# Cross-attention in a decoder layer: early projections one pair later, row maxima by two products, and the rounding of rotated queries and keys on GpSimd

## Chip, cores and metric

One core of a Trainium2 chip. The metric is the device time of one execution in microseconds, the median over several runs. Instruction times come from one profiled execution and are told from the start of its span.

## What is computed

A decoder layer on x of 16 x 64 tokens with 256 channels: self-attention with 16 heads over the 64 tokens of a batch row, then cross-attention, then a mixture of experts. Each part is added to x and followed by a layer norm. The change touches cross-attention, which works on a batch row as 64 channels by 256 positions, with 8 heads of 8 channels:

```python
q = split_heads(_proj(x, Wq, bq))
k = split_heads(_proj(c, Wk, bk))
v = split_heads(_proj(c, Wv, bv))
q = _apply_rotary(q_emb, q)
k = _apply_rotary(k_emb, k)
scores = jnp.einsum('bhtc,bhsc->bhts', q, k) / math.sqrt(K_CH)
p_attn = jax.nn.softmax(scores, axis=-1)
out = jnp.einsum('bhts,bhsc->bhtc', p_attn, v)
```

## The kernel before

The order of all work is written out by hand, one program per engine, and joined by semaphores. Batch rows are taken in 8 pairs. `all_steps` runs self-attention steps `a_step(n)` for the pairs first. In step n a pair's scores are computed (line 1057), the pair before is transposed and multiplied with the values (1069, 1107), and the pair before that is projected out, added and normalised (1084, DVE 798 to 776, GpSimd 441 to 462). Between the last self-attention steps stands `x_early(i)`, i from 0 to 4 behind `a_step(i + 2)`, which prepares the first two pairs for cross-attention.

For each pair, preparation goes through five engines. TensorE projects queries and keys (`projection`, 1154). DVE or ScalarE adds the bias and applies the rotation's factors (`rotate` 823, `biased` 661). GpSimd sums the two parts (`rotated` 475). A high part, rounded to fp32r, is written by ScalarE (`high_part` 619), and GpSimd subtracts it for the low part (`low_part` 479). SyncE then writes both to scratch memory (399) and reads them back, spread over the partitions, into the slots of `qs` and `kmx`: `load_q` three times from scratch (371) and once zeros (373), `load_k` six times (379). That is a block of ten loads per pair.

Cross-attention proper is `x_step(m)`, m from -1 to 16, one batch row a step, eight tiles t in each. TensorE computes first scores of row m + 1 (1249) of which DVE takes the negated maximum per head (834). After the eighth tile `maxima_rows` (1123) turns these maxima from columns into rows by products with an identity matrix. ScalarE copies them from PSUM to `mrow` (`evac_m` 613), and SyncE puts them by DMA into four partitions of the row's query slot (`max_rows` 384). The second scores of the row (1261) are then computed with the maximum already subtracted; their first tile waits for that DMA (`wait_mrow`). It stands at t = 6 of the row's step. ScalarE takes the exponential (633), TensorE multiplies with the values (1135).

SyncE issues in odd step m: the maxima of row m, then the ten loads of pair (m + 3) / 2. In even step m: the maxima of row m, then the write to scratch of pair (m + 4) / 2. So an even row's maxima are queued behind a block of loads. ScalarE's two `high_part` copies stand at t = 0 and 1 of even steps, among the exponentials. GpSimd has in odd steps `spread_values` and `rotated`, in even ones `low_part`, `split_weights` (538 to 540, for the experts) and `norm_factors`.

Of the kernel before, what the change touches and what calls it, by code (L numbers as in the profile page):

```python
# [27 lines left out]
F32 = mybir.dt.float32  # L28
F32R = mybir.dt.float32r
# [17 lines left out]
def done(n):  # L47
    return n + 1
# [27 lines left out]
def build(nc, I, out):  # L76
# [8 lines left out]
    with ctx:  # L85
        def sb(name, shape, dt=F32):
            return ctx.enter_context(nc.sbuf_tensor("b_" + name, shape, dt))
# [38 lines left out]
        ident_r = sb("ident_r", [P, P], F32R)  # L126
        mrow = sb("mrow", [XH // 2, 2, 2, D], F32R)

# [128 lines left out]
        def wait_mrow(eng, b):  # L257

            eng.wait_ge(x_mrow[b % NSLOT], 16 * (b // NSLOT + 1))

# [68 lines left out]
        def _(sp):  # L329
# [27 lines left out]
            for e in range(2):  # L357
                sp.dma_start(kmx[59 + 4 * e:68 + 4 * e:8, :, :, e, :].rearrange("p s g q -> p (s g) q").bitcast(F32),
                             mrow[0:2, 0, 0, :].rearrange("p (o q) -> p o q", o=1).to_broadcast((2, 2 * NSLOT, D)).bitcast(F32)).then_inc(x_consts, 16)
            sp.wait_ge(zeroed, 2)  # L360
# [21 lines left out]
            def max_rows(b):  # L382
                sp.wait_ge(x_mte, done(b))
                sp.dma_start(qs[59:72:4, b % NSLOT].rearrange("p g q -> p (g q)").bitcast(F32),
                             mrow[:, b % 2].rearrange("p g q -> p (g q)").bitcast(F32)).then_inc(x_mrow[b % NSLOT], 16)

# [38 lines left out]
        def _(pool):  # L425
# [51 lines left out]
            def low_part(n, w):  # L477
                pool.wait_ge(x_hi, done(2 * n + w))
                g.tensor_tensor(hilo[:, n % 2, LOW[w]], roped[:, w], hilo[:, n % 2, HIGH[w]].bitcast(F32),
                                ALU.subtract).then_inc(x_lo, 1)  # L480

            def x_early(i):
                if i < 4:
                    rotated(i // 2, i % 2)
                if i:
                    low_part((i - 1) // 2, (i - 1) % 2)

# [87 lines left out]
        def _(sc):  # L575
# [32 lines left out]
            def evac_m(b):  # L608

                sc.wait_ge(x_mt, done(b))  # L610
                if b >= 2:
                    wait_mrow(sc, b - 2)
                a.copy(mrow[:, b % 2].rearrange("p g q -> p (g q)"), bank[0:XH // 2, b % 2, :]).then_inc(x_mte, 1)

            def high_part(n, w):
                sc.wait_ge(x_roped, done(2 * n + w))
                if n >= 2:
                    sc.wait_ge(x_scr, 16 * (n - 1))
                a.copy(hilo[:, n % 2, HIGH[w]], roped[:, w]).then_inc(x_hi, 1)

            def x_early(i):
                if i:
                    high_part((i - 1) // 2, (i - 1) % 2)

            def x_step(m, k):
                for t in range(8):
# [14 lines left out]
                    if t == 4 and k % 2 == 0 and valid(k, m, -4):  # L641
                        transposed_values(pair_of(m, k, -4), h_bank(m))
                    if m >= 0 and t in (0, 1) and k % 2 == 0 and valid(k, m, 4):
                        high_part(pair_of(m, k, 4), t)
                    if m >= -1 and t in (4, 5) and k % 2 and valid(k, m, 5):
# [115 lines left out]
        def _(ve):  # L761
# [6 lines left out]
            link(v.memset(wait_here[:], 1.0))  # L768
            v.tensor_copy(mrow[0:2, 0, 0, :], wait_here[0:2].to_broadcast((2, D)))
            v.memset(kmx[:].bitcast(F32), 0.0).then_inc(kmx_zero, 1)  # L770
# [43 lines left out]
            def x_early(i):  # L814
                if i in (0, 2):
                    rotate(i // 2, 0, 6)
                    rotate(i // 2, 1, 5)
# [206 lines left out]
        def _(pe):  # L1024
# [21 lines left out]
            def a_step(n, k):  # L1046
# [25 lines left out]
                if valid(k, n, -1, NPAIR):  # L1072
                    pe.wait_ge(a_on, done(n - 1))
                    wait_free(pe, a_ot, n - 1, 1)
                    if n in (3, 5):
                        pe.wait_ge(x_rope[1], done((n - 3) // 2))
                    for c in range(2):
                        last = nc.tensor.transpose(bank[:, 5, P * c:P * c + P], on[:, w, c].rearrange("p h d -> p (h d)"), K("ident"))
                    last.then_inc(a_t, 1)
# [31 lines left out]
            def maxima_rows(b):  # L1111
                pe.wait_ge(x_max, done(8 * b + 7))
                wait_free(pe, x_mte, b, 1)
                if b % 2:
                    if valid(b, b, -3):
                        pe.wait_ge(x_on, done(b - 3))
                elif valid(b, b, 4):
                    pe.wait_ge(x_rope[0], done(pair_of(b, b, 4)))
                else:
                    pe.wait_ge(x_hlo, done(pair_of(b, b, -10)))  # L1120
                for gr in range(2):
                    for c in range(2):
                        last = mm(bank[0:XH // 2, b % 2, D * gr + P * c:D * gr + P * c + P], nmax[:, b % 2, c, 4 * gr:4 * gr + 4], ident_r[:],
                                  start=True, stop=True, skip_group_check=True)
                last.then_inc(x_mt, 1)
# [13 lines left out]
            def x_early(i):  # L1139
                if i in (0, 2):  # L1140
                    n = i // 2
# [356 lines left out]
```

## Time and profile before

| | us |
|---|---|
| median of 3 runs | 285.5 (285.34 to 285.99) |
| profiled execution | 285.8 |
| its span | 284.0 |
| TensorE, products | 271.9 busy (96%) |
| DVE | 202.5 (71%) |
| ScalarE | 156.4 (55%) |
| GpSimd | 148.5 (52%) |

The granted TensorE clock is 0.999 of full speed over the span. Self-attention takes the time to about 65 us, cross-attention to about 196 us, the experts the rest. Ends of TensorE's products are modelled, so its busy share includes latency; where it waits is better read from the chain and the waits. Issue times of DMAs on SyncE's queue are the time for which the queue is held, not the transfer.

### The profile page before, as it was taken

The page shows a single profiled execution, that of the slowest core. Times are in us where ns is not written, and L with a number is a line of the kernel's source. Part 1 is how long each engine was busy: PE and PEld are TensorE (multiplying, and loading weights), DVE is VectorE, ACT ScalarE, POOL GpSimd, SP SyncE. Part 2 cuts the span into 40 slices and gives each one's busy share as a digit, 9 for nine tenths or more (in the row PEclk, how much of TensorE's full clock was granted, in tenths as well). Part 3 has the DMA queues.
Part 4 walks back from the last instruction along what each step waited for, and adds up shares of the span by engine and source line. Part 5 has one row for each costly group of instructions (what it writes and reads, how often), then busy time and mean ns, then how long its engine had stood idle before and what let it go on. Part 6 is the DMA issues. An engine that isn't in the chain of part 4 may idle for free.

```text
span 284.0 us, 6502 instructions
## 1 busy us (share of the span) xinstructions
PE 271.9 (96%) x2386; PEld 188.2 (66%) x2386; DVE 202.5 (71%) x443; ACT 156.4 (55%) x325; POOL 148.5 (52%) x238
## 2 busy tenths in 40 slices
PE   8999979999999999999999999999999999999991
PEld 7437867777665555555555545555778888888991
DVE  6646867866888797989988998553776464677454
ACT  1125837572458787879788777675634313232321
POOL 8069267763696464687868739501721193122004
PEclk9999999999999999999999999999999999999999
DMA  6992940144123242414132300000422004122102
GB/s 208 333 164 56 313 167 3 76 123 162 52 87 123 82 128 80 129 79 130 75 116 91 112 26 5 1 2 2 150 74 74 3 0 143 48 74 74 39 0 74
DMA packets 19618, 26.11 MB, mean 92 GB/s; under 512 B 3300, under 2 KB 13844, under 8 KB 19588
## 3 DMA queue, kind: packets, MB, share of 16 engines
q1 hardware_dynamic: 19588, 25.71, 28.7%
q8 instruction: 19, 0.31, 0.4%
q14 instruction: 11, 0.09, 0.1%
HBM read 20.11 MB, written 5.42 MB: 90 GB/s over the span
## 4 chain that ended last, share of the span: by engine, by line
PE 74%; DVE 7%; POOL 6%; issue 5%; ACT 3%; SPq 3%; DMA 1%; POOLq 0%; ACTq 0%; DVEq 0%
PE bank L1135 10%; PE bank L1307 8%; PE bank L1372 7%; PE bank L1249 7%; PE bank L1317 7%; PE bank L1261 6%; PE bank L1040 5%; PE bank L1107 3%; PE bank L1154 3%; PE bank L1057 2%; PE bank L1093 2%; PE bank L1069 2%; PE bank L1029 2%; PE bank L1200 2%; SPq L379 2%
## 5 line engine op out<-in xcount | busy, mean ns | idle before, releaser
L834 DVE TENSOR_REDUCE b_nmax<-bank 128x2 fp32r<-128x512 f32 x128 | 82.0, 684 | 14.2 <-PE bank L1249 13.6
L633 ACT ACTIVATE b_px<-bank 128x512 f32<-128x512 f32 x128 | 71.9, 595 | 27.6 <-PE bank L1261 26.8
L1261 PE MATMUL bank<-b_qs,b_kmx 64*128 64x256 f32 x256 | 51.2, 318 | 1.0 <-DMA b_qs<-b_mrow 0.6
L1249 PE MATMUL bank<-b_kmx,b_qs 64*128 64x512 f32 x128 | 48.3, 450 | 0.2
L1135 PE MATMUL bank<-b_px,b_vst 128*32 128x256 f32 x512 | 40.9, 391 | 0.0
L1261 PEld LDWEIGHTS bank<-b_qs,b_kmx 64*128 64x128 f32 x256 | 32.8, 185 | 6.9 <-ACT b_px L633 3.7
L1249 PEld LDWEIGHTS bank<-b_kmx,b_qs 64*128 64x128 f32 x128 | 23.0, 184 | 16.2 <-issue 7.7
L1372 PE MATMUL bank<-b_w_hi,b_kmx 128*128 128x256 f32 x144 | 26.7, 284 | 0.0
L718 ACT CAST b_kmx<-b_hilo 128x512 fp32r<-128x512 f32 (+1 forms) x20 | 11.5, 577 | 25.8 <-DVE b_hilo L911 25.8
L441 POOL TENSOR_TENSOR b_xst<-b_mv,b_half 128x1 f32<-128x1 f32 x16 | 3.4, 212 | 41.0 <-DVE b_mv L776 41.0
L1307 PE MATMUL bank<-b_hT,b_w_hi 128*128 128x512 f32 (+1 forms) x80 | 23.8, 381 | 0.0
L1317 PE MATMUL bank<-b_hT,b_w_hi 128*128 128x512 f32 (+1 forms) x80 | 23.5, 378 | 0.0
L1372 PEld LDWEIGHTS bank<-b_w_hi,b_kmx 128*128 128x128 f32 x144 | 22.6, 189 | 1.1 <-issue 0.2
L916 DVE TENSOR_TENSOR b_kmx<-b_hilo,b_kmx 128x512 fp32r<-128x512 f32 (+1 forms) x20 | 12.8, 638 | 12.4 <-ACT b_kmx L718 12.4
L449 POOL TENSOR_TENSOR a_km<-a_KT,b_con 128x512 f32<-128x512 f32 x16 | 16.2, 1039 | 7.8 <-DVE a_KT L811 7.5
L1372 PE MATMUL bank<-b_w_lo,b_kmx 128*128 128x256 f32 x72 | 20.2, 281 | 0.0
L903 DVE TENSOR_TENSOR b_hilo<-b_hilo,b_cx 128x512 f32<-128x512 f32 (+1 forms) x18 | 11.4, 631 | 12.4 <-ACT b_hilo L698 12.3
L441 POOL TENSOR_TENSOR b_frstd<-b_fmv,b_half 128x1 f32<-128x1 f32 x8 | 1.7, 218 | 34.7 <-DVE b_fmv L962 34.7
L698 ACT ACTIVATE b_hilo<-bank 128x512 f32<-128x512 f32 (+1 forms) x18 | 9.8, 547 | 14.6 <-PE bank L1307 14.5
L473 POOL TENSOR_TENSOR b_rope<-b_rope,b_con 128x512 f32<-128x512 f32 x6 | 7.6, 1275 | 17.7 <-ACT b_rope L661 17.7
L540 POOL TENSOR_TENSOR b_w_lo<-w_raw,b_w_hi 128x768 fp32r<-128x768 f32 x9 | 16.5, 1833 | 0.7
L1317 PEld LDWEIGHTS bank<-b_hT,b_w_hi 128*128 128x128 f32 x80 | 14.3, 190 | 3.3 <-issue 0.8
(149 smaller groups left out, 572.6 us busy)
## 6 DMA issues: line engine op xcount, KB each, us to landing
xscr<-b_hilo SPq DMA_DIRECT2D x8, 512.0 KB, 2.6
b_cx<-wrows SPq DMA_DIRECT2D x16, 256.0 KB, 3.2
b_qs<-xscr SPq DMA_DIRECT2D x24, 128.0 KB, 2.7
b_kmx<-xscr SPq DMA_DIRECT2D x48, 64.0 KB, 2.5
w_raw<-in_wgu SPq DMA_DIRECT2D x9, 256.0 KB, 4.1
w_raw<-in_wdn SPq DMA_DIRECT2D x9, 128.0 KB, 4.3
a_xT<-in_xT SPq DMA_DIRECT2D x2, 512.0 KB, 5.1
b_x<-in_x SPq DMA_DIRECT2D x1, 1024.0 KB, 11.0
```

The costliest lines, as they stand in the source:

```text
L449: g.tensor_tensor(km[:, n % 2, gr], KT[:, gr, (n + 2) * P:(n + 3) * P].rearrange("p (o t) -> p o t", o=1).to_broadcast((P, 4, P)), K("head ...
L540: g.tensor_tensor(w_lo[:, e], raw, w_hi[:, e].bitcast(F32), ALU.subtract).then_inc(f_wlo, 1)
L633: a.activation(px[:, tb // 4, S2_HEAD[tb % 4]].rearrange("p c q -> p (c q)"), bank[:, 5 + tb % 2, :], ACT.Exp, scale=float(XD) ** -0.5).th ...
L834: v.tensor_reduce(nmax[:, (k + 1) % 2, c, 4 * gr + 2 * hp:4 * gr + 2 * hp + 2], bank[:, s1_bank(8 * (m + 1) + t), :].rearrange("p (h k) -> ...
L916: v.tensor_tensor(act_r(i, 1)[:, 0:nt], act[:, i % 2, 0:nt], act_r(i, 0)[:, 0:nt].bitcast(F32), ALU.subtract).then_inc(f_alo, 1)
L1040: last = mm(bank[:, p0_bank(n), :], wqkv[:, w, c, P * gr:P * gr + P], xT[:, c, 512 * hf:512 * hf + 512], start=c == 0, stop=c == 1)
L1135: last = mm(bank[XROW * j:XROW * j + XROW, 7, 0:D], vst[:, n % 2, c, b % 2, at:at + XROW], px[:, gr, j, c, :], start=gr == 0 and c == 0, s ...
L1249: mm(bank[:, s1_bank(8 * b + t), :], qs[r, b % NSLOT, gr, P * c:P * c + P], kmx[r, b % NSLOT, gr].rearrange("p e k -> p (e k)"), start=Tru ...
L1261: last = mm(bank[:, 5 + tb % 2, D * c:D * c + D], kmx[r, s, gr, j % 2, P * c:P * c + P], qs[r, s, gr, :], start=True, stop=True, skip_grou ...
L1307: last = mm(bank[:, GATE, 0:nt], w[:, e, c * F:c * F + F], hT[:, hp, c, t], start=c == 0 and n == 0, stop=c == 1 and n == 2)
L1317: last = mm(bank[:, UP, 0:nt], w[:, e, (2 + c) * F:(2 + c) * F + F], hT[:, hp, c, t], start=c == 0 and n == 0, stop=c == 1 and n == 2)
L1372: last = mm(acc(tt), act_r(i, ap)[:, P * t:P * t + P], w[:, e, 4 * F:WE], start=ei == 0 and ACC[tt][1] == 0 and n == 0, stop=last_expert a ...
```

## The change

It has three parts. First, TensorE, DVE and GpSimd do the early projections of pairs 0 and 1 at i = 1 and 3, behind `a_step(3)` and `a_step(5)`, where they stood at i = 0 and 2. Both halves of a pair (queries and keys) are then summed together, and rounded and subtracted together at i = 2 and 4.

Second, `maxima_rows` makes two products of 128x8 with 128 columns, where it made four of 128x4. The result is 8 rows of 256, where it was 4 rows of 512. `mrow` and ScalarE's copy take that shape. The four target partitions hold two groups of heads side by side, so SyncE now issues two DMAs of 4 rows x 256 where it issued one of 4 x 512, and the semaphore counts to 32.

Third, from pair 2 on the high part is rounded by GpSimd, directly ahead of its subtraction; ScalarE's copies at t = 0 and 1 are gone, and the wait for the scratch write two pairs back moves to GpSimd. Pairs 0 and 1 stay on ScalarE.

```diff
-        mrow = sb("mrow", [XH // 2, 2, 2, D], F32R)
+        mrow = sb("mrow", [XH, 2, D], F32R)
...
-            eng.wait_ge(x_mrow[b % NSLOT], 16 * (b // NSLOT + 1))
+            eng.wait_ge(x_mrow[b % NSLOT], 32 * (b // NSLOT + 1))
...
-                sp.dma_start(qs[59:72:4, b % NSLOT].rearrange("p g q -> p (g q)").bitcast(F32),
-                             mrow[:, b % 2].rearrange("p g q -> p (g q)").bitcast(F32)).then_inc(x_mrow[b % NSLOT], 16)
+                for gr in range(2):
+                    sp.dma_start(qs[59:72:4, b % NSLOT, gr].bitcast(F32),
+                                 mrow[4 * gr:4 * gr + 4, b % 2].bitcast(F32)).then_inc(x_mrow[b % NSLOT], 16)
...
             def low_part(n, w):
-                pool.wait_ge(x_hi, done(2 * n + w))
+                if n < 2:
+                    pool.wait_ge(x_hi, done(2 * n + w))
+                else:
+                    pool.wait_ge(x_scr, 16 * (n - 1))
+                    pool.wait_ge(x_roped, done(2 * n + w))
+                    link(g.tensor_copy(hilo[:, n % 2, HIGH[w]], roped[:, w]))
...
             def x_early(i):
-                if i < 4:
-                    rotated(i // 2, i % 2)
-                if i:
-                    low_part((i - 1) // 2, (i - 1) % 2)
+                for w in range(2):
+                    if i in (1, 3):
+                        rotated(i // 2, w)
+                    if i in (2, 4):
+                        low_part(i // 2 - 1, w)
...
-                a.copy(mrow[:, b % 2].rearrange("p g q -> p (g q)"), bank[0:XH // 2, b % 2, :]).then_inc(x_mte, 1)
+                a.copy(mrow[:, b % 2], bank[0:XH, b % 2, 0:D]).then_inc(x_mte, 1)
...
-                if n >= 2:
-                    sc.wait_ge(x_scr, 16 * (n - 1))
...
-                if i:
-                    high_part((i - 1) // 2, (i - 1) % 2)
+                if i in (2, 4):
+                    high_part(i // 2 - 1, 0)
+                    high_part(i // 2 - 1, 1)
...
-                    if m >= 0 and t in (0, 1) and k % 2 == 0 and valid(k, m, 4):
-                        high_part(pair_of(m, k, 4), t)
...
-                if i in (0, 2):
+                if i in (1, 3):
                     rotate(i // 2, 0, 6)
                     rotate(i // 2, 1, 5)
...
-                    if n in (3, 5):
-                        pe.wait_ge(x_rope[1], done((n - 3) // 2))
+                    if n in (4, 6):
+                        pe.wait_ge(x_rope[1], done((n - 4) // 2))
...
-                for gr in range(2):
-                    for c in range(2):
-                        last = mm(bank[0:XH // 2, b % 2, D * gr + P * c:D * gr + P * c + P], nmax[:, b % 2, c, 4 * gr:4 * gr + 4], ident_r[:],
-                                  start=True, stop=True, skip_group_check=True)
+                for c in range(2):
+                    last = mm(bank[0:XH, b % 2, P * c:P * c + P], nmax[:, b % 2, c, :], ident_r[:],
+                              start=True, stop=True, skip_group_check=True)
...
-                if i in (0, 2):
+                if i in (1, 3):
                     n = i // 2
```

## Rows read from the trace of the kernel before

**Rows 1.** The page: the chain that ended last, shares by engine.

```profile
PE 74%; DVE 7%; POOL 6%; issue 5%; ACT 3%; SPq 3%; DMA 1%; POOLq 0%; ACTq 0%; DVEq 0%
```

**Rows 2.** Waits, whole span: who waited for whom, us, times, longest.

```profile
POOL b_hilo L479 <- ACT b_hilo L619: 3.3, 5, 0.7
...
PE bank L1261 <- DMA b_qs<-b_mrow: 0.6, 1, 0.6
```

**Rows 3.** Start and us: chain at 36 us, and GpSimd's row from the timeline.

```profile
36.11 1.51 issue
37.62 1.10 PE bank L1154 x14
...
36.96 0.55 POOL L462 TENSOR_SCALAR b_x<-b_ysum,b_xst 128x256 f32<-128x256 f32 x1
```

**Rows 4.** The chain in cross-attention, around the maxima products of row 4.

```profile
103.26 0.33 PE bank L1123 x4
103.59 0.32 PE bank L1249
```

**Rows 5.** Instructions by line and shape: busy us, mean ns, idle before.

```profile
L613 ACT CAST b_mrow<-bank 4x512 fp32r<-4x512 f32 x16 | 9.1, 570 | 1.7 <-PE bank L1123 1.7
L619 ACT CAST b_hilo<-b_roped 128x256 fp32r<-128x256 f32 x16 | 6.4, 403 | 0.8 <-POOL b_roped L475 0.7
L668 ACT COPY b_pvs<-bank 128x256 f32<-128x256 f32 x16 | 6.0, 377 | 0.9 <-PE bank L1135 0.9
L568 POOL CAST b_qs<-b_x 128x256 fp32r<-128x256 f32 x4 | 2.1, 528 | 0.0
L547 POOL CAST b_rw_r<-b_rw 128x256 fp32r<-128x256 f32 x1 | 0.4, 400 | 0.0
```

**Rows 6.** Timeline of SyncE's queue, 80 to 163 us: start, us held, line.

```profile
80.79 0.33 SPq L399 DMA_DIRECT2D xscr<-b_hilo  x1
83.41 2.56 SPq L371 DMA_DIRECT2D b_qs<-xscr  x3
90.84 0.64 SPq L384 DMA_DIRECT2D b_qs<-b_mrow  x1
101.00 3.78 SPq L379 DMA_DIRECT2D b_kmx<-xscr  x6
104.83 0.64 SPq L384 DMA_DIRECT2D b_qs<-b_mrow  x1
114.56 3.78 SPq L379 DMA_DIRECT2D b_kmx<-xscr  x6
118.95 0.64 SPq L384 DMA_DIRECT2D b_qs<-b_mrow  x1
148.69 0.64 SPq L384 DMA_DIRECT2D b_qs<-b_mrow  x1
155.43 0.64 SPq L384 DMA_DIRECT2D b_qs<-b_mrow  x1
158.82 4.57 SPq L379 DMA_DIRECT2D b_kmx<-xscr  x6
```

**Rows 7.** The chain: row 12's maxima DMA, from issue to landing.

```profile
163.44 1.88 DMA b_qs<-b_mrow
```

**Rows 8.** Timeline of TensorE: first second scores of rows 2, 4, 6, 10, 11, 12.

```profile
93.22 0.50 PE L1261 MATMUL bank<-b_qs,b_kmx 64*128 64x256 f32 x2
107.42 0.61 PE L1261 MATMUL bank<-b_qs,b_kmx 64*128 64x256 f32 x3
121.72 0.39 PE L1261 MATMUL bank<-b_qs,b_kmx 64*128 64x256 f32 x1
151.04 0.50 PE L1261 MATMUL bank<-b_qs,b_kmx 64*128 64x256 f32 x2
157.43 0.61 PE L1261 MATMUL bank<-b_qs,b_kmx 64*128 64x256 f32 x3
165.36 0.51 PE L1261 MATMUL bank<-b_qs,b_kmx 64*128 64x256 f32 x4 [0.57 <-DMA b_qs<-b_mrow]
```

More of the change, by code:

```diff
@@ L358, in _ @@
                 sp.dma_start(kmx[59 + 4 * e:68 + 4 * e:8, :, :, e, :].rearrange("p s g q -> p (s g) q").bitcast(F32),
-                             mrow[0:2, 0, 0, :].rearrange("p (o q) -> p o q", o=1).to_broadcast((2, 2 * NSLOT, D)).bitcast(F32)).then_inc(x_consts, 16)
+                             mrow[0:2, 0, :].rearrange("p (o q) -> p o q", o=1).to_broadcast((2, 2 * NSLOT, D)).bitcast(F32)).then_inc(x_consts, 16)
             sp.wait_ge(zeroed, 2)
@@ L768, in _ @@
             link(v.memset(wait_here[:], 1.0))
-            v.tensor_copy(mrow[0:2, 0, 0, :], wait_here[0:2].to_broadcast((2, D)))
+            v.tensor_copy(mrow[0:2, 0, :], wait_here[0:2].to_broadcast((2, D)))
             v.memset(kmx[:].bitcast(F32), 0.0).then_inc(kmx_zero, 1)
```

## Prediction

> **What bounds the kernel now.** I first read by engine what the last chain consists of: TensorE holds 74% of it [rows 1]. So a saving on another engine counts only where TensorE waits for it, and the question for each edit is what TensorE waits for next. The waits by engine come second: in the whole run TensorE waits once for a DMA that brings the maxima into the queries' rows, 0.6 us, and GpSimd waits 3.3 us for ScalarE's rounding [rows 2]. Third, the chain in order of time. It has one plain hole in self-attention: 1.51 us from 36.11 on, in which TensorE waits for the first pair's normalised tokens; GpSimd finishes them at 37.51 (36.96 and 0.55), and the projections of that pair start at 37.62 [rows 3]. In cross-attention the chain is nearly all TensorE, with four maxima products in 0.33 us per batch row and scores right behind [rows 4]. Fourth, and for this change the most useful, SyncE's queue beside the times at which TensorE starts the second scores of a batch row (line 1261), because these need that row's maxima in the tile of queries [rows 6, 8].
>
> **Early projections one pair later.** It removes the wait for the first normalised pair, 1.51 us [rows 3]: one pair later these tokens are old. The products themselves (1.10 us in the row) are moved, not removed, and the DVE work behind them (four operations) moves along, so the delay which they bring to the next step of self-attention comes once per projection as before. Each queue that it is moved past: GpSimd now does both sums of a pair in one place and both subtractions two places on, at the place where the last of them stood before, so the pair's write to scratch memory moves by no more than one operation (about 0.7 us) against the rest, and the 1.5 us gained come off too. What is due next is the first scores of cross-attention, which need pair 0's loads; that pair's write now no longer stands behind the second pair's sum, so I expect these loads in time. I cost it at nothing; if the cover were gone it would be that 0.7 us. Gain: 1.5 us.
>
> **Maxima by two products.** On TensorE the four products take 0.33 us [rows 4], so two save 0.165 us, at 16 rows 2.6 us at most, where TensorE is what is waited for. On ScalarE the copy of 4x512 takes 570 ns; the copy of 8x256 is like the 128x256 copy of line 668, 377 ns: 0.19 us less [rows 5]. On SyncE it adds one issue per batch row. Such an issue holds the queue 0.64 to 0.65 us with its gap [rows 6]. That lands in two ways.
> In rows whose maxima are ready when SyncE is free, the later half arrives 0.65 - 0.165 - 0.19 = 0.3 us later, or 0.45 where ScalarE came to its copy late for reasons of its own and only the 0.19 counts.
> In an even row SyncE comes from a block of ten loads that it began behind the odd row's maxima. Both rows' extra issues then stand ahead: the odd one moves the loads, the even one the landing. That is 2 x 0.65 less 0.165 and 0.19: 0.95 us later, or 1.1 where ScalarE was late.
> Whether it costs anything is the slack: start of the second scores, less start of the DMA and 1.88 us of landing [rows 7]. [rows 6, 7, 8] give
> row 2: 93.22 - 90.84 - 1.88 = 0.50
> row 4: 107.42 - 104.83 - 1.88 = 0.71
> row 6: 121.72 - 118.95 - 1.88 = 0.89
> row 10: 151.04 - 148.69 - 1.88 = 0.47
> row 11: 157.43 - 155.43 - 1.88 = 0.12
> row 12: 165.36 - 163.44 - 1.88 = 0.04.
> Row 8 repeats row 6, and row 13 repeats row 11. Rows 0, 14 and 15 and the other odd rows lose nothing. In rows 4, 10 and 12 the maxima DMA is issued as soon as the loads end (101.00 + 3.78 = 104.78, issue at 104.83; 158.82 + 4.57 = 163.39, issue at 163.44); in row 6 the loads end at 114.56 + 3.78 = 118.34, 0.61 before the issue, so of the 0.95 only 0.3 remain [rows 6, 7].
> So row 4 costs 0.95 - 0.71 = 0.2, row 10 1.1 - 0.47 = 0.6, row 12 1.1 - 0.04 = 1.1 (row 11's own 0.3 lies inside it), row 13 0.45 - 0.12 = 0.35. Rows 6 and 8 keep a gain, bounded by TensorE's two savings (0.33) plus what ScalarE gives (below) and by the slack, 0.89 - 0.3: 0.6 each. The last two rows gain 0.2 together. Costs 2.25, gains 1.4: it costs 0.85 us without row 2.
>
> **GpSimd rounds.** ScalarE loses twelve casts of 403 ns [rows 5], two in each of six even steps, which stand between its exponentials. Bounds: all 0.8 us of a step, or nothing; I take 0.4, since ScalarE is behind TensorE only around those exponentials. It counts in rows 6 and 8 (used above); in rows 2, 4 and 10 the landing of the maxima hides it. On GpSimd the cast of 128x256 is 400 or 528 ns in the rows at hand [rows 5], plus some 0.08 us for its own link: 1.0 to 1.2 us per pair, against the wait of 0.66 us for ScalarE that goes away (3.3 us in five pairs [rows 2]). From pair 3 on that is at most 0.5 us and it is covered: the write is issued early in the even step, its loads late in the odd one.
> Pair 2 is the exception. There GpSimd did not wait for ScalarE, so the full 1.06 us comes on top, the write moves from 80.79, and with it the loads, which began at 83.41 because they waited for that write [rows 6]. Loads 1.06 later and the even row's second issue 0.65 later make 1.7; less the slack of 0.50 this is 1.2 us in row 2. If the cast is 528 ns it is 1.45, if loads lose their slow issue it is 0.8.
> The SBUF page of the Trainium skill (Who interferes with whom) says that a DVE instruction with two SBUF inputs blocks a GpSimd instruction that reads SBUF, and a reduction does not. DVE is mostly in reductions there, so by that rule the lower row, 400 ns, holds; by the upper one pair 2 would cost 0.25 us more. No row here shows such a block next to a cast.
>
> **Sum.** -1.5 (projections) + 0.85 (maxima) + 1.2 (pair 2) = +0.55. Where TensorE has stood still, DVE and ScalarE have caught up and the tiles behind it run a little shorter; row 12 with its 0.57 us of wait [rows 8] already has that in it, so I take 0.3 off for rows 2, 4 and 10 together: +0.25 us. The profiled execution is 285.8 us (span 284.0), so 286.05; it lies 0.3 above the median of the runs, 285.5. Forecast: 285.7.
>
> **Rivals.**
> (a) The maxima land sooner than I say: each DMA carries half the bytes, and if it lands 0.6 us sooner, or the second issue is not serial, the delay in bound rows falls from 0.95 to 0.35. Then row 2 costs 0.6, row 4 gains 0.4, rows 6 and 8 gain 0.7 each, row 10 comes out even, row 12 costs 0.5, rows 13 to 15 gain 0.3: -1.0, with the projections -2.5, that is 283.3 by the profiled execution and 283.0 by the median. For it: so far only one wait for such a DMA is on record [rows 2]. Against: issues stand at 0.64 us in a row, one after another [rows 6].
> The DMA page of the Trainium skill (Anatomy of one DMA) gives some 2 us fixed, nearly all of it the receipt of the write, whatever the size; by that rule the landing would stay at the row's 1.88 and this rival loses that half of its case.
> (b) Slower: SyncE's block of loads is longer. An issue that took about 0.6 us takes about twice that now and then; row 12's block of key loads is 4.57 against 3.78 [rows 6]. I assume that such slow issues stay in the blocks where they are. If one falls into the blocks ahead of rows 6 and 8 too, each goes from a gain of 0.6 to 0.3 + 0.8 - 0.89 = a cost of 0.2: 1.6 us more, 287.3. It decides from a block that is 0.6 us longer.
> (c) The early change does nothing: TensorE's hole is not removed but reappears one pair later, on GpSimd's masked keys, which now stand behind two sums instead of one. Price 1.5 us: 287.2.
>
> **How the numbers follow.** Forecast 0.38, (a) 0.33, (b) 0.21, (c) 0.08. The range runs from just below (a) to just past (b): 282.7 to 287.4. A measurement of this kernel tells about 0.2%, 0.57 us, from no change, so "same" is 284.9 to 286.1. Of the forecast's 0.38, 0.31 lie within it and the rest on both sides, a little more below: faster 0.37, same 0.31, slower 0.32.
>
> **What would show it.** Right: no hole ahead of the first projections and the first scores of cross-attention 1.5 us earlier; in even rows the second scores start 1.9 us after the start of the second maxima DMA, with TensorE waiting for that DMA in rows 2, 4, 10 and 12; row 2 worst. Wrong: few such waits (a); waits in all even rows (b); a hole ahead of line 1057 (c). What would break it otherwise: a cast on GpSimd well over 0.53 us, or maxima products that give back nothing because DVE's reductions hold the tiles.

## The result, and the profile after

The changed kernel takes 284.51 us (median of 20 runs, 282.67 to 286.13), the kernel before beside it on the same chip 285.94 us (20 runs, 284.84 to 286.69): ratio 0.9954, interval 0.9932 to 0.9977. It is 0.46% or 1.3 us faster. The forecast was 285.7 us, 0.2 us above the median of before.

The profiled execution took 285.94 us with a span of 284.0 us, as long as the span of before. Its mean granted TensorE clock is 0.981, while the seven of the 20 runs with a clock of 0.995 or more took 282.67 to 283.71 us (mean 283.1), and the eight at 0.987 or less 285.07 to 286.13 us. (Every profiled execution, of either kernel, ends with some 0.7 to 4 us at half clock, so the ten that have no other fall show a mean of 0.994 to 0.999.)

From the page of the changed kernel: the busy rows, the granted clock in 40 slices, one row of the DMA queues, the chain by engine.

```profile
PE 271.8 (96%) x2354; PEld 186.1 (66%) x2354; DVE 202.2 (71%) x443; ACT 149.0 (52%) x313; POOL 153.3 (54%) x250
...
PEclk9999999999999599999999999999999999999997
...
q8 instruction: 19, 0.31, 0.4%
...
PE 72%; DVE 7%; SPq 5%; issue 5%; POOL 4%; ACT 3%; DMA 2%; POOLq 0%; DVEq 0%; ACTq 0%
```

Two things answer to [rows 1]: SyncE's queue and the DMAs have a larger share of the chain, and slice 14 (92 to 99 us) has half the granted clock. The waits of the changed kernel over the whole span, the whole-span answer to [rows 2]: waiting engine, what it waited for, us, times, longest.

```profile
PEld bank L1264 <- DMA b_qs<-b_mrow: 3.0, 4, 1.6
...
PE bank L1264 <- DMA b_qs<-b_mrow: 1.9, 2, 1.3
```

The second scores (now line 1264) wait for the maxima at two places instead of one, 1.9 us instead of 0.6, and their weight loads (PEld) at four (rows 2 and 12, and 0.2 us each in rows 11 and 13); GpSimd's 3.3 us of waiting for ScalarE's rounding are gone. The chain in self-attention, where [rows 3] had the hole:

```profile
36.27 1.02 PE bank L1061 x16
37.30 1.02 PE bank L1073 x8
...
41.42 1.03 PE bank L1157 x14
```

The projections (line 1157) follow without a hole. The chain around row 2's second scores:

```profile
89.39 0.59 SPq L379
89.99 0.04 issue
90.03 0.64 SPq L385
90.68 0.04 issue
90.72 1.74 DMA b_qs<-b_mrow
92.46 0.04 issue
92.50 0.80 PE bank L1264 x4
```

Each DMA issue ends when the next begins: six key loads, the first maxima issue, the second, 1.74 us of landing, scores. SyncE's queue, answering to [rows 6] (start, us held, line):

```profile
80.37 0.32 SPq L400 DMA_DIRECT2D xscr<-b_hilo  x1
...
86.20 3.79 SPq L379 DMA_DIRECT2D b_kmx<-xscr  x6
90.03 1.32 SPq L385 DMA_DIRECT2D b_qs<-b_mrow  x2
...
144.56 3.78 SPq L379 DMA_DIRECT2D b_kmx<-xscr  x6
148.39 1.32 SPq L385 DMA_DIRECT2D b_qs<-b_mrow  x2
...
158.94 3.78 SPq L379 DMA_DIRECT2D b_kmx<-xscr  x6
```

The maxima now hold the queue 1.32 us per even row. But the key loads ahead of row 12 took 3.78 us where [rows 6] has 4.57. TensorE's timeline, answering to [rows 8] (in brackets: idle before, and its releaser):

```profile
92.50 0.80 PE L1264 MATMUL bank<-b_qs,b_kmx 64*128 64x256 f32 x4 [1.33 <-DMA b_qs<-b_mrow]
...
165.26 0.51 PE L1264 MATMUL bank<-b_qs,b_kmx 64*128 64x256 f32 x4 [0.61 <-DMA b_qs<-b_mrow]
```

And what follows row 2's wait, by stretches (us; busy of PE, PEld, DVE, ACT, POOL with instructions; granted clock; DMA share; GB/s):

```profile
85.00:91.16 6.16, 6.11 (x57) 3.28 (x57) 5.50 (x10) 5.06 (x11) 5.48 (x8) 1.00 0.44 136
91.16:92.50 1.34, 0.01 (x1) 0.00 (x1) 1.15 (x3) 0.00 (x0) 1.21 (x2) 1.00 0.24 86
92.50:99.30 6.80, 6.80 (x45) 3.27 (x45) 3.27 (x5) 3.90 (x8) 2.35 (x3) 0.50 0.17 68
99.30:105.00 5.70, 5.64 (x64) 2.99 (x60) 3.97 (x8) 3.46 (x8) 2.14 (x3) 1.00 0.41 124
```

TensorE stands for 1.34 us from 91.16 us on; then its granted clock is 0.50, the 1.2 GHz level, for 6.8 us in which it is busy throughout, and then 1.00 (2.4 GHz) again. In the profiled execution of before it was 0.999 over the whole span.

Where the time went, row by row: change of the distance between the first second scores of one batch row and those of the next, from the two timelines. The third column is a variant run in the experiments (e4, the changed kernel with pair 2 rounded by ScalarE), which had no such fall. (Rows 1, 14 and 15, each within 0.11 us of before, are left out.)

```
us against before        forecast   changed kernel   e4
first second scores       -1.5         -1.30       -1.47
row 2                     +1.2         +0.62       +0.14
rows 3 and 4              +0.2         +1.75       -0.27
rows 5 and 6              -0.6         -0.48       -0.54
rows 7 and 8              -0.6         -0.42       -0.39
rows 9 and 10             +0.6         -0.28       -0.29
rows 11 and 12            +1.1         +0.04       +0.05
row 13                    +0.35        +0.16       +0.15
```

Of the signs that the prediction had named for being right, some came: no hole, first scores of cross-attention 1.4 us earlier (63.82 for 65.19), row 2's wait the worst. The waits expected in rows 4 and 10 did not.

### The profile page after: what moved, and what is told of

Read it like the earlier page. It is cut to its first block, busy times and chain, and to the rows that moved or that the text cites. A ratio compares the mean times of both kernels' runs of the same rounds, so it can differ in the third digit from the quotient of the medians.

```text
span 284.0 us, 6454 instructions
## 1 busy us (share of the span) xinstructions
PE 271.8 (96%) x2354; PEld 186.1 (66%) x2354; DVE 202.2 (71%) x443; ACT 149.0 (52%) x313; POOL 153.3 (54%) x250
## 4 chain that ended last, share of the span: by engine, by line
PE 72%; DVE 7%; SPq 5%; issue 5%; POOL 4%; ACT 3%; DMA 2%; POOLq 0%; DVEq 0%; ACTq 0%
PE bank L1138 9%; PE bank L1310 8%; PE bank L1375 7%; PE bank L1320 7%; PE bank L1252 7%; PE bank L1264 6%; PE bank L1044 5%; PE bank L1111 3%; PE bank L1157 3%; SPq L379 3%; PE bank L1097 2%; PE bank L1061 2%; PE bank L1073 2%; PE bank L1033 2%; PE bank L1203 2%
## 5 line engine op out<-in xcount | busy, mean ns | idle before, releaser
L1264 PE MATMUL bank<-b_qs,b_kmx 64*128 64x256 f32 x256 | 50.1, 324 | 2.3 <-DMA b_qs<-b_mrow 1.9
L1252 PE MATMUL bank<-b_kmx,b_qs 64*128 64x512 f32 x128 | 49.8, 461 | 0.3 <-DVE b_nmax L838 0.2
L1138 PE MATMUL bank<-b_px,b_vst 128*32 128x256 f32 x512 | 42.2, 402 | 0.0
L1252 PEld LDWEIGHTS bank<-b_kmx,b_qs 64*128 64x128 f32 x128 | 23.6, 189 | 17.0 <-issue 7.6
L1138 PEld LDWEIGHTS bank<-b_px,b_vst 128*32 128x32 f32 x512 | 10.2, 109 | 10.1 <-issue 2.0
```

The source lines that it names most:

```text
L1138: last = mm(bank[XROW * j:XROW * j + XROW, 7, 0:D], vst[:, n % 2, c, b % 2, at:at + XROW], px[:, gr, j, c, :], start=gr == 0 and c == 0, s ...
L1252: mm(bank[:, s1_bank(8 * b + t), :], qs[r, b % NSLOT, gr, P * c:P * c + P], kmx[r, b % NSLOT, gr].rearrange("p e k -> p (e k)"), start=Tru ...
L1264: last = mm(bank[:, 5 + tb % 2, D * c:D * c + D], kmx[r, s, gr, j % 2, P * c:P * c + P], qs[r, s, gr, :], start=True, stop=True, skip_grou ...
```

## Experiments

Each ratio is against the kernel before on the same chip, with its 95% interval. The distances between the rows' second scores come from one execution each and are the sharper measure of where time goes. A row "lasts" from the first second scores of the row before it to its own.

**e1, the early projections alone.** The edit is the change's own in `x_early` of GpSimd, ScalarE, DVE and TensorE, for example

```diff
             def x_early(i):
-                if i in (0, 2):
+                if i in (1, 3):
                     n = i // 2
```

> The kernel before with the early projections moved one pair later and nothing else. My theory: the 1.51 us hole ahead of the first projections goes and nothing takes its place, so -1.5 us, the first scores of cross-attention start about 1.5 us sooner and all behind them keeps its distances. Rival (c) of the prediction: the hole comes back one pair later on the masked keys, 0 us. Second rival: the projections shift the granted clock, which the profile would show as a mean under 0.999 with a loss of a microsecond or more.

Measured: 283.93 us, 0.9921 (0.9892 to 0.995), against 285.63: 1.7 us by the medians, 2.3 by the ratio. The chain in e1:

```profile
38.42 1.02 PE bank L1095 x16
39.44 0.99 PE bank L1109 x32
40.43 1.03 PE bank L1156 x14
```

No hole ahead of the projections, none one pair later, and the first scores of cross-attention start at 62.80 us instead of 65.19. That is 2.4 us, not 1.5, but this start differs from execution to execution. In the eleven traces with the early change the first second scores start at 76.99 to 78.79 us, on average at 77.9, in the three without it (before, e2, e3) at 79.13 to 79.50, on average at 79.3: 1.4 us apart. The first step holds and rival (c) falls. The second rival, a shift of the clock, does not show in the profiled execution (0.998); one of the six executions took 288.06 us at a clock of 0.985.

**e2, the maxima by two products alone.** Two products, one copy of 8x256, two DMAs per row, nothing else:

```diff
-                sp.dma_start(qs[59:72:4, b % NSLOT].rearrange("p g q -> p (g q)").bitcast(F32),
-                             mrow[:, b % 2].rearrange("p g q -> p (g q)").bitcast(F32)).then_inc(x_mrow[b % NSLOT], 16)
+                for gr in range(2):
+                    sp.dma_start(qs[59:72:4, b % NSLOT, gr].bitcast(F32),
+                                 mrow[4 * gr:4 * gr + 4, b % 2].bitcast(F32)).then_inc(x_mrow[b % NSLOT], 16)
```

> The kernel before with maxima by two products, the 8x256 copy and two DMAs, nothing else. By the slack sums of the prediction: row 2 +0.15 (its loads wait for their write, so only the second issue counts), row 4 +0.2, rows 6 and 8 -0.3 each, row 10 +0.6, row 12 +1.1, row 13 +0.3, the last two -0.2: about +1.5 us, or +1.2 with what the engines make up. Rival: TensorE gets its 0.165 us in nearly all of the 16 rows and the landings hardly bind: -1.5 to -2.5 us.

Measured: 285.99 us, 1.0024 (0.9993 to 1.0055): a cost of about 0.7 us by the ratio, 0.4 by the medians, with an interval that includes zero, where 1.2 to 1.5 was expected. Row 12 carries it, and rows 10 and 4, expected at +0.6 and +0.2, carry nothing; TensorE's timeline of e2 and its stretches after the wait:

```profile
165.91 0.51 PE L1261 MATMUL bank<-b_qs,b_kmx 64*128 64x256 f32 x4 [1.55 <-DMA b_qs<-b_mrow]
```

```profile
167.60:171.00 3.40, 3.40 (x22) 1.96 (x22) 2.18 (x7) 2.24 (x6) 2.58 (x8) 0.51 0.00 0
```

Row 12 takes 8.81 us instead of 7.94 (its maxima landed 2.29 us after the issue, not 1.8), and row 13, part of it at half clock, 7.02 instead of 6.24. The saving on TensorE is smaller than counted: rows 6, 8 and 10 last 7.68, 7.68 and 7.69 us against 7.69, 7.68 and 7.70 before. Odd rows show it (rows 3 and 5: 6.47 and 6.50 against 6.61 and 6.62). Row 4 is shorter too, 7.36 against 7.59; why is not shown.

**e3, the rounding on GpSimd alone.**

```diff
+                    pool.wait_ge(x_roped, done(2 * n + w))
+                    link(g.tensor_copy(hilo[:, n % 2, HIGH[w]], roped[:, w]))
...
-                    if m >= 0 and t in (0, 1) and k % 2 == 0 and valid(k, m, 4):
-                        high_part(pair_of(m, k, 4), t)
```

> The kernel before with GpSimd rounding from pair 2 on, nothing else. My theory: pair 2's loads start 1.06 us later, which costs row 2 about 0.5 us (slack 0.50); in five further even rows ScalarE is relieved and nothing waits for the maxima, so TensorE gains 0.2 to 0.4 us in each: -0.5 to -1.5 us in all, with no fall of the granted clock. Rival: ScalarE's casts were hidden, so +0.5 us. Rival: TensorE's wait at row 2 brings the clock down as in the changed kernel (0.50 of full speed from 92.5 to 98.7 us there): then up to +3 us in some runs, with mean clocks of 0.98 to 0.99.

Measured: 283.81 us, 0.9921 (0.9892 to 0.995), some 1.8 us faster by the medians, 2.3 by the ratio. That is more than the 0.5 to 1.5 expected of this part alone; with the second issue beside it the prediction had it at a loss. Rows 4, 6, 8 and 10 last 7.21, 7.37, 7.38 and 7.38 us against 7.59, 7.69, 7.68 and 7.70: each is 0.3 to 0.4 us shorter. With one issue per row, the maxima of rows 4 and 10 still have slack, so the relief shows there too. Row 2 waits 0.56 us for its maxima and lasts no longer than before (7.57).

**e4, the changed kernel with pair 2 rounded by ScalarE.**

```diff
             def low_part(n, w):
-                if n < 2:
+                if n < 3:
                     pool.wait_ge(x_hi, done(2 * n + w))
...
+                    if m == 0 and t in (0, 1):
+                        high_part(2, t)
```

> The changed kernel, but ScalarE still rounds pair 2 as before; GpSimd rounds from pair 3 on. It takes away what makes row 2's maxima late: pair 2's write and loads come 1 us sooner. If TensorE's wait of 1.33 us at row 2 is what brings the clock to 0.50 behind it, the wait shrinks to about 0.3 us, the clock stays at 0.99 or more in every run and the time is 1.1 us below the best runs of the changed kernel: about 281.5 to 282.5, with little spread. Rival: the clock falls all the same, so the runs still spread from 282 to 286 with mean clocks of 0.98 to 0.997.

Measured: 283.15 us (282.27 to 283.3 in four runs), 0.9895 (0.9863 to 0.9928), clocks 0.993 to 0.998. Row 2's wait is 0.82 us, not the 0.3 expected, and the time misses the 281.5 to 282.5 that went with it; but no fall follows it, and none of the four runs shows one:

```profile
91.85 0.51 PE L1268 MATMUL bank<-b_qs,b_kmx 64*128 64x256 f32 x4 [0.82 <-DMA b_qs<-b_mrow]
```

Against the changed kernel 0.5 us of row 2 and 2.0 us of rows 3 and 4 are gone (the table above).

**e5, the code shifted by 56 TensorE instructions.** In e4 the key loads ahead of rows 10 and 12 had lost the slow issues which before had. The trace has a row for transfers of the instruction stream, 16 KB each, 19 in the run; in the kernel before they coincide with SyncE's long issues (0.60 us otherwise): fetches at 98.1, 146.1 and 159.5, issues of 1.26 us at 98.41, 1.38 at 145.99 and 1.38 at 159.47. As the change makes the instruction streams shorter, they come at other times. In e5 the eleven products of e4's warm-up, at the start of the program, become seven and 18 tiny ones; in the trace that is 28 matmuls and 28 weight loads more:

```diff
-            for _ in range(11):
+            for _ in range(7):
                 last = mm(bank[:, 7, 0:P], xwo[:], xwo[:], start=True, stop=True)
+            for _ in range(18):
+                last = mm(bank[0:32, 7, 0:32], xwo[:, 0:32], xwo[:, 0:32], start=True, stop=True)
```

> e4 with 56 more TensorE instructions at the very start (4 of the 11 warm-up products give way to 18 small ones of 32x32), nothing else. Theory: a SyncE issue lasts 0.3 to 0.8 us longer while a 16 KB piece of the instruction stream is fetched, and such a fetch comes once per some 260 TensorE instructions; the changed kernel has 4 fewer per batch row, so the fetches slid out of the load blocks ahead of rows 10 and 12 (7.24 and 7.23 us before, 6.44 after). With 56 more they come 2.7 us sooner (56 of 260 at 12.5 us each) and fall into these blocks again: 6.8 to 7.3 us, row 10 and row 12 each 0.4 to 0.8 us later, in all 0.5 to 1.5 us slower than e4. Rival: the long issues have another cause (traffic of the loads themselves) and the blocks stay at 6.44; the time stays within 0.3 us of e4.

Measured: 284.32 us, 0.994 (0.9911 to 0.9969), against 0.9895 of e4: 1.3 us lost (the two intervals touch; the rows below say the same). SyncE's queue in e4, then in e5:

```profile
141.85 3.79 SPq L379 DMA_DIRECT2D b_kmx<-xscr  x6
...
156.22 3.78 SPq L379 DMA_DIRECT2D b_kmx<-xscr  x6
```

```profile
141.60 4.80 SPq L379 DMA_DIRECT2D b_kmx<-xscr  x6
146.44 1.32 SPq L385 DMA_DIRECT2D b_qs<-b_mrow  x2
...
156.96 4.23 SPq L379 DMA_DIRECT2D b_kmx<-xscr  x6
```

And the DMA queues (packets, MB, share of the engines) while row 10's key loads are issued, first e4 from 141.9 to 145.6 us, then e5 from 141.7 to 146.3:

```profile
q1 hardware_dynamic: 541, 0.55, 49.7%
```

```profile
q1 hardware_dynamic: 502, 0.52, 38.8%
q8 instruction: 1, 0.02, 1.5%
```

The same six issues take 3.79 us without a fetch among them and 4.80 with one, and row 10 grows from 7.42 to 8.43 us, row 12 from 7.90 to 8.34. The fetches came 3.7 and 3.2 us sooner than in e4 (143.05 for 146.76, 157.29 for 160.53). The rival, traffic of the loads themselves, falls: that traffic is the same in both.

**e6, two spare DMAs ahead of row 6's maxima**, to lengthen a wait of TensorE at another row. The base is e4; e11 and e12 below are built alike. TensorE's wait counts the spare DMAs too:

```diff
-            eng.wait_ge(x_mrow[b % NSLOT], 32 * (b // NSLOT + 1))
+            eng.wait_ge(x_mrow[b % NSLOT], 32 * (b // NSLOT + 1) + (32 if b in (6, 12) else 0))
...
+                if b == 6:
+                    for gr in range(2):
+                        sp.dma_start(spare[gr], mrow[4 * gr:4 * gr + 4, b % 2].bitcast(F32)).then_inc(x_mrow[0], 16)
```

> e4 with two more DMAs of the same rows to an unused buffer in device memory ahead of row 6's maxima, which makes TensorE wait 1.0 to 1.4 us there instead of about 0.1. Theory on the clock: a TensorE wait of 1.3 us or more inside cross-attention can bring the granted clock to 0.50 right behind it for 3 to 7 us (92.49 in the changed kernel behind row 2, 167.64 in e2 behind row 12). Then besides 1.2 us for the wait some runs lose 1.5 to 3 us more and show mean clocks of 0.98 to 0.99; median 284.4 to 286. Rival: the fall belongs to a place or to chance, and all runs are 1.2 us above e4 with clocks of 0.993 or more.

Measured: 284.15 us, 0.9928 (0.99 to 0.9957), 0.9 us above e4 by the ratios. Row 6 waits 0.89 us and lasts 8.69 us instead of 7.30; the clocks are 0.993 to 0.999, no fall. The wait stayed under the 1.0 to 1.4 us meant, so it says nothing of waits of 1.3 us.

**e7, one DMA of the maxima** (e4 without the second issue; the second four heads are computed without their shift by the maximum, so this part of the computation is left out):

```diff
-                for gr in range(2):
-                    sp.dma_start(qs[59:72:4, b % NSLOT, gr].bitcast(F32),
-                                 mrow[4 * gr:4 * gr + 4, b % 2].bitcast(F32)).then_inc(x_mrow[b % NSLOT], 16)
+                sp.dma_start(qs[59:72:4, b % NSLOT, 0].bitcast(F32),
+                             mrow[0:4, b % 2].bitcast(F32)).then_inc(x_mrow[b % NSLOT], 16)
```

> e4, but the second half of the maxima (heads 4 to 7) is not moved: one DMA of 4x256 per row. It leaves out that half of the shift before the exponential, so it shows the time without the second issue. Theory: the second issue costs 0.65 us per bound landing, twice behind a load block; without it rows 2, 10, 12 and 13 lose their waits and row 11 too: 1.5 to 2.5 us faster than e4, about 281. Rival: landings are masked by TensorE's own work, 0 to -0.5 us.

Measured: 279.96 us, 0.9785 (0.9744 to 0.9826), against 0.9895 of e4: 3.1 us, and 3.0 us between the first and the last row's second scores, more than the 1.5 to 2.5 expected. TensorE waits nowhere for the maxima; row 2 lasts 6.70 us and row 4 6.83, against 7.72 and 7.46 in e4. So the second issue costs 3.1 us in e4, more than the two products and the smaller copy give: against e10 below, without any of the three, e7 is 2.5 us faster by the ratios.

**e8, the last two key loads behind the even row's maxima** (e4):

```diff
-                    load_k(n)
+                    load_k(n, 0, 6 if n < 2 else 4)
+                if k % 2 == 0 and m > 0 and valid(k, m, 2):
+                    load_k(pair_of(m, k, 2), 4, 6)
```

> e4 with the last two of the six key loads of a pair issued behind the even row's maxima instead of ahead of them (from pair 2 on). Theory: even rows' maxima leave 1.3 us sooner, which takes TensorE's waits at rows 2, 4, 10 and 12 away (1.4 us of waiting on record in e4) and leaves 1.5 us and more until the next pair's first scores: 0.8 to 1.4 us faster than e4, about 282. Rival: the last key loads land too late for the next pair's first scores, and the gain is lost or turned into 1 us more.

Measured: 283.03 us, 0.9885 (0.9845 to 0.9925), the same as e4; the rival held. The waits for the maxima are gone (0.04 us is left), yet rows 3, 5, 9 and 13 last 7.12, 7.24, 7.74 and 7.17 us against 6.47, 6.46, 7.07 and 6.39: the chain of e8 names the key loads instead (DMA `b_kmx<-xscr`, 5% of the span). The queue's time was moved, not saved.

**e9, early projections and rounding without the maxima part; e10, e9 with pair 2 rounded by ScalarE** (e10 adds to e9 the edit of e4).

> The changed kernel without its second part: early projections and rounding on GpSimd, but maxima by four products, the 4x512 copy and one DMA as before. The parts measured alone gave -1.7 (e1), +0.4 (e2) and -1.8 us (e3). If they add up, this is 3.5 us under the kernel before, 282.2 or 2 us below the changed one; row 2 then has 0.6 us of waiting as in e3. Rival: early projections and rounding overlap (both start pair 2 sooner or later), and only 2.5 us come.

> e9 with pair 2 still rounded by ScalarE. The candidate for the best version: row 2 keeps its slack, no landing binds but row 12's. Theory: 0.3 to 0.6 us below e9, about 281.8, mean clock 0.993 or more in every run. Rival: ScalarE's two casts at pair 2 cost as much as the wait they avoid, so the same as e9.

Measured: e9 282.75 us, 0.9898 (0.9876 to 0.9919); e10 281.72 us, 0.9872 (0.9848 to 0.9897), which beats both kernels. TensorE's row 2 in e10, then e10's chain by engine:

```profile
91.56 0.51 PE L1268 MATMUL bank<-b_qs,b_kmx 64*128 64x256 f32 x4 [0.21 <-DMA b_qs<-b_mrow]
```

```profile
PE 70%; DVE 6%; SPq 5%; DMA 5%; issue 5%; POOL 4%; ACT 3%; POOLq 0%; DVEq 0%; ACTq 0%
```

By the ratios the maxima part costs 0.0056 on top of e9, 1.6 us with the falls of the clock, and 0.0023 on top of e10 (in e4), 0.7 us without them; the second pair of intervals overlaps, but from the first to the last row's second scores e4 loses 0.7 us against e10 too. e2 gave 0.7 us on top of the kernel before. By the medians e1 and e3 give less together than apart (2.9 us in e9 against 1.7 and 1.8). By the traces they add up: the 1.4 us of the early change and the 1.6 us that e9 gains between the first and the last row's second scores, where e3 gains 1.7.

**e11, four spare DMAs at row 6; e12, two spare DMAs at row 2** (both as e6).

> e6 with four spare DMAs instead of two, so that TensorE waits about 2 us at row 6 where it waited 0.9 (e6, no fall of the clock, time 1.0 above e4). If the length of the wait decides on the fall, this one falls in most runs: 2.1 us for the wait and 1.5 to 3.4 us more, 286.5 to 289, mean clock under 0.99. Rival: place or chance decides; then about 285.3 with clocks of 0.993 or more.

> e4 with two spare DMAs ahead of row 2's maxima, so that TensorE waits about 1.8 us at row 2, where the changed kernel waited 1.33. It asks whether the place matters: if a wait there is what brings the clock down, the clock falls in many runs and the time is 1.1 us for the wait and 1 to 3 us more above e4, 284.5 to 287.5, with mean clocks from 0.98 to 0.997 as in the changed kernel. Rival: no fall, 284.3 with clocks of 0.993 or more.

Measured: e11 284.72 us, 0.9969 (0.994 to 0.9998), clocks 0.984 to 0.999. Its wait at row 6 came to 1.07 us, not to the 2 us meant, and shows no fall, but row 2, waiting 0.95 us in that execution, is followed after 1.85 us by 3.4 us at 0.50. e12: 286.35 us, 1.0033 (1.0002 to 1.0064), clocks 0.97 to 0.99 in all twelve runs. TensorE's timeline, its stretches, and the key loads ahead of row 12 in e12:

```profile
92.15 0.51 PE L1272 MATMUL bank<-b_qs,b_kmx 64*128 64x256 f32 x4 [1.72 <-DMA b_qs<-b_mrow]
...
165.76 0.80 PE L1272 MATMUL bank<-b_qs,b_kmx 64*128 64x256 f32 x4 [2.56 <-DMA b_qs<-b_mrow]
```

```profile
90.00:92.20 2.20, 0.48 (x4) 0.17 (x3) 1.15 (x3) 0.00 (x0) 2.06 (x3) 1.00 0.16 59
93.00:96.40 3.40, 3.40 (x26) 1.49 (x20) 1.90 (x3) 2.30 (x6) 0.91 (x3) 0.50 0.07 29
...
165.70:171.50 5.80, 5.74 (x34) 2.92 (x36) 2.83 (x7) 3.09 (x7) 2.73 (x8) 0.50 0.00 0
```

```profile
157.53 4.92 SPq L380 DMA_DIRECT2D b_kmx<-xscr  x6
```

Two more DMA issues at row 2 cost 3.9 us by the ratios (1.0033 against 0.9895), at row 6 the same two 0.9. e12 lengthens row 2's wait by 0.9 us only. The rest is row 12's wait, 1.9 us longer than in e4, and time at half clock. No spare DMA stands at row 12: in this execution a fetch met the key loads ahead of it (4.92 us for 3.78), and the maxima landed 2.55 us after their issue, not 1.8. The clock fell there at 164.71 us, 1.5 us into the wait.

## Why the prediction missed, step by step

It forecast no gain and there was one of 1.3 us; where the clock does not fall (e4, and the seven runs at full clock) it is nearly 3. One assumption was wrong and made the forecast too slow; one effect was missing and made it too fast.

**Early projections: right.** -1.5 forecast; -1.4 between eleven traces with it and three without, -1.7 by e1's medians. No hole reappeared, and the loads came in time: the 0.7 us that was costed at nothing stayed hidden.

**"I assume that such slow issues stay in the blocks where they are": the step that failed.** The ten loads ahead of rows 2, 4, 10 and 12 took 7.39, 7.07, 7.24 and 7.23 us before and 6.86, 6.73, 6.44 and 6.44 after (6.59 ahead of row 4 in e4). Put these lengths, and a landing 0.12 us sooner (below), into the prediction's own slack sums:

```
us         forecast sum          shorter block   landing   gives    measured
row 2      1.7 - 0.50 = +1.2         -0.53        -0.12    +0.55    +0.62
row 4      0.95 - 0.71 = +0.2        -0.48        -0.12    -0.4     -0.27 (e4)
row 10     1.1 - 0.47 = +0.6         -0.80        -0.12    -0.3     -0.28
row 12     1.1 - 0.04 = +1.1         -0.79        -0.12    +0.15    +0.04
```

(The measured values of rows 4, 10 and 12 include the odd row before each.) So the way of summing holds within 0.15 us; its input was wrong by 2.6 us over four rows. e5 puts the slow issues back by moving TensorE's instruction stream and nothing else: 7.45 and 6.88 us ahead of rows 10 and 12, and 1.3 us on the run. The other variants say which part of the change had moved them. With four maxima products (before, e1, e3, e9, e10) the blocks ahead of rows 10 and 12 take 6.91 to 7.25 us; with two (changed kernel, e4, e6, e7, e11) 6.43 to 6.46, the exceptions being row 12 in e2 (6.83) and in e12 (7.58). They belong to the fetches of code, not to a place, and an edit that changes the number of instructions can move them. Rival (b) saw the price of one such issue, but only as a loss.

**Maxima by two products: serial issue right, the rows wrong, the size near by luck.** Forecast +0.85, or 1.2 to 1.5 without ScalarE's relief, as e2's expectation has it; measured +0.7 where the clock stays up (e4 against e10; e2 gives 0.7 too, with one fall in its profiled execution). The forecast had 0.6 and 1.1 us of it in rows 10 and 12. There e4 and e10 agree within 0.04 us (7.42 and 7.38, 7.90 and 7.91), because e10 still has the long blocks (7.05 and 7.04 us) and e4 does not; the loss is in row 2 (7.72 against 7.22) and row 4 (7.46 against 6.91). With the fetches put back into these blocks the part costs 1.9 us by the ratios (e5 against e10, whose intervals do not overlap). The second issue stands in series, 0.64 us, and e7 prices it at 3.1 us. The saving on TensorE of 0.33 us for rows 6 and 8 was over-sized: 0.13 us in the odd row, nothing in rows 6, 8 and 10 (e2), so that each pair of rows gained 0.42 to 0.48 us instead of 0.6, mostly ScalarE's relief. The copy of 8x256 took 357 ns, forecast 377:

```profile
L620 ACT CAST b_mrow<-bank 8x256 fp32r<-8x256 f32 x16 | 5.7, 357 | 2.4 <-PE bank L1126 2.4
...
L484 POOL CAST b_hilo<-b_roped 128x256 fp32r<-128x256 f32 x12 | 4.8, 401 | 0.0
...
L624 ACT CAST b_hilo<-b_roped 128x256 fp32r<-128x256 f32 x4 | 1.4, 403 | 0.0
```

(instructions by line and shape, changed kernel, answering to [rows 5].) Rival (a) wanted a landing 0.6 us sooner with half the bytes. The landing took 1.74 and 1.76 us in rows 2 and 12 of the changed kernel, against 1.88 in [rows 7] and 1.94 and 1.95 in row 2 of e10 and e3, whose DMAs carry 8 KB: 0.1 to 0.2 us sooner. The page "DMA: Bandwidth & Descriptors" of the Trainium skill (Anatomy of one DMA, which is about the path of DMAs that GpSimd issues) has a fixed cost of some 2 us, the same for every size; these DMAs, issued by SyncE, agree but for this 0.1 to 0.2.

**Pair 2 on GpSimd: the delay right, the clock missing.** The loads ahead of row 2 began at 83.12 us, after 83.41 before, while row 1's second scores began 1.35 us earlier: 1.06 us later against the rest, the forecast's number. What came of it was +0.62 in row 2, 0.5 of which e4 takes back. The cast was the lower row, 401 ns, with DVE's reductions beside it. The page "SBUF — State Buffer" of the Trainium skill (Who interferes with whom) says that a reduction does not block GpSimd; the trace agrees, with that 401 ns. Against e4 the changed kernel loses another 2.0 us in rows 3 and 4, at half clock: the 1.06 us of pair 2 and the 0.64 us of the second issue meet in one TensorE wait, 1.33 us, and the clock falls behind it. Where the wait is shortened, falls become rare: 10 of the 20 runs of the changed kernel have a mean clock of 0.991 or less, but only 4 of the 38 of e4 to e8, in which row 2 waits 0.82 us or less (all four in e5, whose row 12 waits 1.06 us). The fall is the distance between the 283.1 us at full clock and the median of 284.5. No step of the prediction had it.

**ScalarE's relief: right in size and place.** 0.4 forecast, 0.3 to 0.4 in e3. e3 shows it in rows 4 and 10 too, but there the maxima have one issue and their slack; with two issues the landing decides, as said, and the sums above need no relief.

**Sum.** Forecast +0.25; blocks -2.6; landings -0.5; rows 5 to 8 +0.3: -2.55, against -2.8 in e4 (last row's second scores) and by the runs at full clock (283.1 against 285.94). The falls of the clock then cost 1.4 us in the median.

**Rival (a)'s 283.0** is what the kernel does at full clock, but its reason, a much sooner landing, is not what was found: that number was met by luck.

**Open:** what decides whether the clock falls. In cross-attention waits of 1.33 us (row 2), 1.55 (row 12 of e2) and 1.72 (row 2 of e12) were followed by a fall, one of 2.56 (row 12 of e12) had it inside; 0.82 (row 2), 0.61 to 0.62 (row 12), 0.89 and 1.07 (row 6) and 1.06 (row 12 of e5) were not followed by one, and 0.95 at row 2 of e11 was. Length alone does not decide: the hole of [rows 3], longer than the wait of 1.33 us and like it with TensorE busy before and behind, brought no fall in any of the three kernels that have it (before, e2, e3). Its stretch in the kernel before, with the granted clock of 1.00 third from the end:

```profile
36.11:37.62 1.51, 0.00 (x1) 0.03 (x1) 0.68 (x2) 0.00 (x0) 1.21 (x3) 1.00 1.05 364
```

Nor are falls the changed kernel's alone: a mean clock of 0.991 or less, as a single fall of 3.4 us gives in the profiled executions of e2 and e11, stands in 7 of the 60 runs of the kernel before that were made beside the experiments, in 3 of 12 of e2, 4 of 12 of e11 and all 12 of e12. How long the waits were in the executions that were not profiled is not known.

What a fetch does to an issue of SyncE (a shared port, a shared ring) was not tried. The traces show how it looks: between 50 and 200 us the fourteen kernels have 52 issues over 0.7 us, and 51 of them meet a fetch and end 0.32 to 0.39 us after it ends, as if held until it is over. But not every issue that meets one is held: the issues that carry the maxima took 0.58 to 0.64 us in all 28 cases (in the changed kernel at 163.45 us, under a fetch from 163.12 to 164.05), and the first load of a block 0.61 to 0.66. That is the other half of why the slow issues vanished: in the changed kernel the fetches that had met the blocks ahead of rows 10 and 12 came just behind them, under issues that they do not lengthen.

## What to carry to other kernels

Before splitting a DMA in two, count its issue (here 0.64 us) at every place where a block of issues stands ahead of something that TensorE waits for: here the second issue took more than the saved products gave, and the best version, 281.7 us, leaves that part out. A cost read from a slow issue belongs to that build's instruction count, so forecast with and without it. Where several delays meet in one TensorE wait, as in the 1.33 us here, allow for a fall of the clock behind it (here 2.0 us, in half of the runs), but as a chance: the 1.51 us hole had none.

## What the runs showed of the hardware

- A load issued by SyncE inside a block of loads is lengthened from 0.60 us to up to 1.73 us when a 16 KB transfer of the instruction stream runs, and ends 0.32 to 0.39 us after it (kernel before at 98.41, 145.99 and 159.47 us; e5 at 142.87 with 1.60 and 157.60 with 1.03; e12 at 160.71 with 1.73). The issues of the maxima under such a transfer kept their 0.58 to 0.64 us. There are 19 transfers for some 5000 TensorE instructions, so about one per 260 if all belong to TensorE.
- The granted clock of TensorE went from 1.00 to 0.50 at the end of a wait of 1.33 us (changed kernel), 1.7 us behind one of 1.55 (e2), 1.85 us behind one of 0.95 (e11) and inside one of 2.56 (e12), and stayed there for 3.4 to 6.8 us of nearly full work; in the changed kernel the next row lasted 9.13 us instead of 6.47. A wait of 1.51 us in self-attention brought no fall in three kernels.
- A small DMA between two tiles in SBUF landed 1.73 to 1.78 us after its issue started with 4 KB in 14 of 17 cases that the chains show (2.29, 2.31 and 2.55 in the others), and 1.88 to 2.03 with 8 KB.
